# Finishing three output tiles on ScalarE and GpSimd, and one tile of products moved ahead of the last down quarter

## The diff under test

ScalarE multiplies by the inverse deviation (`scale`) and GpSimd adds the shift (`shift`) for three tiles: batch 2's tile 3 and the last batch's tiles 1 and 2. VectorE finishes the last batch's tiles 0 and 3. On TensorE, all of tile 1's products in the last batch now stand before `down_half(1, 1)`. ScalarE's copy of rows for tile 1 is moved ahead of `gelu_half(1, 0)`, and its copies for tiles 2 and 3 ahead of `gelu_half(1, 1)`. On VectorE, the residue of the last quarter (`lo_hidden_half(1, 1)`) and tile 0's finish move behind tile 1's `centre`. The last stores are issued in the order of tiles 0, 1, 3, 2.

```diff
--- before.py
+++ after.py
@@ -175,8 +175,8 @@
             return x_raw[:, b - 1, :, :].rearrange("q k s -> q (k s)").rearrange("q (t h) -> q t h", h=H)
 
 
-        SHARED_T = 1
-        LAST_ON_DVE = [t for t in range(TT) if t != SHARED_T]
+        SHARED = [(LAST - 1, 3), (LAST, 1), (LAST, 2)]
+        LAST_ON_DVE = [0, 3]
 
         block = ctx.enter_context(nc.Block())
 
@@ -216,7 +216,11 @@
             def store(b):
                 for c in range(2):
                     ts = slice(2 * c, 2 * c + 2)
-                    sp.wait_ge(norm_done, TT * b + 2 * c + 2)
+                    if (b, 2 * c + 1) in SHARED:
+                        sp.wait_ge(norm_done, TT * b + 2 * c + 1)
+                        sp.wait_ge(shifted, SHARED.index((b, 2 * c + 1)) + 1)
+                    else:
+                        sp.wait_ge(norm_done, TT * b + 2 * c + 2)
                     sp.dma_start(out_rows[b, :, ts, :], result[:, b % 2, ts, :]).then_inc(stored[b][c], DMA)
 
 
@@ -248,11 +252,11 @@
             load_rows(LAST)
             for b in range(1, LAST):
                 store(b)
-            for t in range(TT):
-                if t == SHARED_T:
-                    sp.wait_ge(shifted, 1)
-                else:
+            for t in (0, 1, 3, 2):
+                if t in LAST_ON_DVE:
                     sp.wait_ge(last_norm_done, LAST_ON_DVE.index(t) + 1)
+                else:
+                    sp.wait_ge(shifted, SHARED.index((LAST, t)) + 1)
                 sp.dma_start(out_rows[LAST, :, t, :], result[:, LAST % 2, t, :]).then_inc(stored_last[t], DMA)
 
             for b in range(LAST):
@@ -283,6 +287,11 @@
                 pool.wait_ge(var_done, TT * b + t1)
                 nc.gpsimd.tensor_tensor(rstd[:, b % 2, t0:t1], var_eps[:, b % 2, t0:t1], minus_half[:, t0:t1],
                                         ALU.pow).then_inc(rstd_done, t1 - t0)
+
+            def shift(b, t):
+                pool.wait_ge(scaled, SHARED.index((b, t)) + 1)
+                nc.gpsimd.tensor_tensor(result[:, b % 2, t, :], result[:, b % 2, t, :], ln_gb[:, b, 1, :],
+                                        ALU.add).then_inc(shifted, 1)
 
             nc.gpsimd.memset(ident[:], 0.0).then_inc(ident_zero, 1)
             nc.gpsimd.memset(minus_half[:], -0.5).then_inc(half_done, 1)
@@ -325,12 +334,13 @@
                     lo_wd(b + 1, 1)
                     inverse_std(b, 0, 2)
                     inverse_std(b, 2, TT)
-            for t in range(3):
-                inverse_std(LAST, t, t + 1)
-            pool.wait_ge(scaled, 1)
-            nc.gpsimd.tensor_tensor(result[:, LAST % 2, SHARED_T, :], result[:, LAST % 2, SHARED_T, :],
-                                    ln_gb[:, LAST, 1, :], ALU.add).then_inc(shifted, 1)
+            shift(LAST - 1, 3)
+            inverse_std(LAST, 0, 1)
+            inverse_std(LAST, 1, 2)
+            shift(LAST, 1)
+            inverse_std(LAST, 2, 3)
             inverse_std(LAST, 3, TT)
+            shift(LAST, 2)
 
         @block.scalar
         def _(act):
@@ -353,7 +363,10 @@
 
             def copy_rows(b, t):
                 act.wait_ge(rows_in[b], DMA)
-                act.wait_ge(norm_done, TT * (b - 1) + t + 1)
+                if (b - 1, t) in SHARED:
+                    act.wait_ge(scaled, SHARED.index((b - 1, t)) + 1)
+                else:
+                    act.wait_ge(norm_done, TT * (b - 1) + t + 1)
                 nc.scalar.activation(y_ps[:, t, :], rows_of(b)[:, t, :], ACT.Copy).then_inc(copied, 1)
 
             def gelu(b, j):
@@ -371,6 +384,13 @@
                                      bias=bias_down(LAST, j)).then_inc(hid_hi_done, 1)
                 nc.scalar.activation(hid_ps[:, q, j, 0:S // 2], hid_ps[:, q, j, 0:S // 2], ACT.Gelu,
                                      bias=bias_down(LAST, j)).then_inc(hid_done, 1)
+
+            def scale(b, t):
+                act.wait_ge(rstd_done, TT * b + t + 1)
+                act.wait_ge(centred, TT * b + t + 1)
+                act.wait_ge(stored[b - 2][t // 2], DMA)
+                nc.scalar.activation(result[:, b % 2, t, :], y_ps[:, t, :], ACT.Copy,
+                                     scale=rstd[:, b % 2, t:t + 1]).then_inc(scaled, 1)
 
             for c in range(2):
                 act.dma_start(x_raw[:, 0, HALF * c:HALF * (c + 1), :], x_cols[0, c]).then_inc(x_in[0][c], DMA)
@@ -408,15 +428,14 @@
             gelu_half(0, 0)
             gelu_half(0, 1)
             copy_rows(LAST, 0)
+            copy_rows(LAST, 1)
             gelu_half(1, 0)
-            copy_rows(LAST, 1)
-            gelu_half(1, 1)
+            scale(LAST - 1, 3)
             copy_rows(LAST, 2)
             copy_rows(LAST, 3)
-            act.wait_ge(rstd_done, TT * LAST + SHARED_T + 1)
-            act.wait_ge(centred, TT * LAST + SHARED_T + 1)
-            nc.scalar.activation(result[:, LAST % 2, SHARED_T, :], y_ps[:, SHARED_T, :], ACT.Copy,
-                                 scale=rstd[:, LAST % 2, SHARED_T:SHARED_T + 1]).then_inc(scaled, 1)
+            gelu_half(1, 1)
+            scale(LAST, 1)
+            scale(LAST, 2)
 
         @block.vector
         def _(dve):
@@ -535,16 +554,17 @@
                     lo_hidden(b + 1, 1)
                 else:
                     lo_hidden_half(1, 0)
-                finish(b, 3)
+                if (b, 3) not in SHARED:
+                    finish(b, 3)
             for t in range(TT):
                 tile_stats(LAST, t)
                 moments(LAST, t)
                 shift_var(LAST, t, t + 1)
                 centre(LAST, t)
-                if t in LAST_ON_DVE:
-                    finish(LAST, t)
-                if t == 0:
+                if t == 1:
                     lo_hidden_half(1, 1)
+                    finish(LAST, 0)
+            finish(LAST, 3)
 
         @block.tensor
         def _(pe):
@@ -710,11 +730,10 @@
             down_half(0, 0)
             down_half(0, 1)
             down_half(1, 0)
-            up(LAST, 0, 0)
-            up(LAST, 0, 1)
+            for t in range(2):
+                for j in range(JT):
+                    up(LAST, t, j)
             down_half(1, 1)
-            up(LAST, 1, 0)
-            up(LAST, 1, 1)
             for t in range(2, TT):
                 for j in range(JT):
                     up(LAST, t, j)
```

More of the change, by code:

```diff
@@ L250, in _ @@
                 store(b)
-            for t in range(TT):
-                if t == SHARED_T:
-                    sp.wait_ge(shifted, 1)
+            for t in (0, 1, 3, 2):
+                if t in LAST_ON_DVE:
+                    sp.wait_ge(last_norm_done, LAST_ON_DVE.index(t) + 1)
                 else:
-                    sp.wait_ge(last_norm_done, LAST_ON_DVE.index(t) + 1)
+                    sp.wait_ge(shifted, SHARED.index((LAST, t)) + 1)
                 sp.dma_start(out_rows[LAST, :, t, :], result[:, LAST % 2, t, :]).then_inc(stored_last[t], DMA)
```

## What the kernel has to compute

```python
Wd, bd, Wu, bu = W_down[stream], b_down[stream], W_up[stream], b_up[stream]
g, b = ln_w[stream], ln_b[stream]
h = jnp.einsum('bsh,bhk->bsk', hidden_states, Wd) + bd[:, None, :]
h = jax.nn.gelu(h, approximate=False)
h = jnp.einsum('bsk,bkh->bsh', h, Wu) + bu[:, None, :]
h = residual + h
mean = jnp.mean(h, axis=-1, keepdims=True)
var = jnp.mean(jnp.square(h - mean), axis=-1, keepdims=True)
h = (h - mean) * jax.lax.rsqrt(var + LN_EPS)
return h * g[:, None, :] + b[:, None, :]
```

## Where the time went without the edit

| | us |
|---|---|
| median of 3 runs (67.34 to 67.76) | 67.52 |
| the profiled execution, its own time | 67.25 |
| its span in the trace | 65.5 |
| PE (TensorE) busy | 55.1 (84%) |
| DVE (VectorE) busy | 52.1 (79%) |
| ACT (ScalarE) busy | 32.4 (49%) |
| POOL (GpSimd) busy | 41.2 (63%) |

### One profiled run, no edit

The page is one execution under the profiler, slowest core; times in us unless marked ns, Lnnn a source line. Parts: engine busy times, 40 slices in busy tenths (PEclk is TensorE's granted clock), DMA queues, the critical chain, the costliest instruction groups (busy, mean ns, idle before and its releaser), DMA issues. The chain is left out here.

```text
span 65.5 us, 910 instructions
## 1 busy us (share of the span) xinstructions
PE 55.1 (84%) x254; PEld 43.7 (67%) x254; DVE 52.1 (79%) x103; ACT 32.4 (49%) x51; POOL 41.2 (63%) x50
## 2 busy tenths in 40 slices
PE   0999799978799999999999999999999999950000
PEld 0989446845588888878888888789996787820000
DVE  0049999799099996979998597999999999999900
ACT  0160036999811429999900999950469146040000
POOL 5600052059999759999999999999479111336300
PEclk9999999999999999999999999999999999999985
DMA  0898999279999999999999999994005234400850
GB/s 0 272 373 234 259 313 388 93 181 424 295 375 445 417 402 423 415 413 435 391 414 403 413 408 448 395 413 180 30 0 222 98 137 183 160 0 0 300 183 8
DMA packets 5058, 17.92 MB, mean 273 GB/s; under 512 B 694, under 2 KB 694, under 8 KB 4668
## 3 DMA queue, kind: packets, MB, share of 16 engines
q1 hardware_dynamic: 4608, 16.80, 66.8%
q10 hardware_dynamic: 444, 1.06, 4.5%
HBM read 13.66 MB, written 4.19 MB: 272 GB/s over the span
## 5 line engine op out<-in xcount | busy, mean ns | idle before, releaser
L650 PE MATMUL y_ps<-wu_lo,hid_hi 128*128 128x512 f32 x32 | 12.6, 399 | 0.7 <-POOL wu_lo L279 0.7
L643 PE MATMUL y_ps<-wu_hi,hid_hi 128*128 128x512 f32 x32 | 12.7, 398 | 0.4 <-ACT wu_hi L352 0.4
L268 POOL TENSOR_TENSOR x_lo<-x_raw,x_hi 128x512 fp32r<-128x512 f32 x10 | 12.9, 1319 | 0.0
L279 POOL TENSOR_TENSOR wu_lo<-w_raw,wu_hi 128x512 fp32r<-128x512 f32 x8 | 10.6, 1349 | 3.6 <-ACT wu_hi L352 3.6
L284 POOL TENSOR_TENSOR rstd<-var_eps,minus_half 128x2 f32<-128x2 f32 (+1 forms) x10 | 6.4, 644 | 9.5 <-DVE var_eps L453 9.5
L674 PE MATMUL y_ps<-wu_hi,hid_lo 128*128 128x512 f32 x32 | 12.0, 391 | 0.0
L445 DVE BATCH_NORM_STATS2 stats<-y_ps 128x6 f32<-128x512 f32 x16 | 10.5, 685 | 1.8 <-PE y_ps L674 1.8
L462 DVE SCALAR_TENSOR_TENSOR y_ps<-y_ps,mean_var,ln_gb 128x512 f32<-128x512 f32 x16 | 11.4, 748 | 0.0
L472 DVE SCALAR_TENSOR_TENSOR result<-y_ps,rstd,ln_gb 128x512 f32<-128x512 f32 x15 | 10.9, 746 | 0.4 <-POOL rstd L284 0.2
L596 PE MATMUL hid_ps<-x_hi,wd_hi 128*128 128x512 f32 x20 | 8.2, 409 | 0.0
L274 POOL TENSOR_TENSOR wd_lo<-w_raw,wd_hi 128x512 fp32r<-128x512 f32 x6 | 7.9, 1319 | 0.0
(11 more groups left out here) (51 smaller groups left out, 91.9 us busy)
## 6 DMA issues: line engine op xcount, KB each, us to landing
x_raw<-x_cols SPq DMA_DIRECT2D x6, 512.0 KB, 7.9
x_raw<-x_rows SPq DMA_DIRECT2D x3, 1024.0 KB, 11.8
out<-result SPq DMA_DIRECT2D x6, 512.0 KB, 7.7
w_raw<-weights SPq DMA_DIRECT2D x4, 512.0 KB, 9.2
ln_gb<-ln_rows SPq DMA_DIRECT2D x4, 512.0 KB, 14.1
w_raw<-weights SPq DMA_DIRECT2D x3, 516.0 KB, 10.7
x_raw<-x_cols ACTq DMA_DIRECT2D x2, 512.0 KB, 3.7
out<-result SPq DMA_DIRECT2D x4, 256.0 KB, 2.5
```

What stands on the lines that cost most here:

```text
L268: nc.gpsimd.tensor_tensor(x_lo[:, b % 2, k, :], x_raw[:, b, k, :], x_hi[:, b % 2, k, :].bitcast(F32), ALU.subtract).then_inc(x_lo_done, 1)
L279: nc.gpsimd.tensor_tensor(wu_lo[:, b % 2, j, :], raw_wu(b, j, j + 1)[:, 0, :], wu_hi[:, b % 2, j, :].bitcast(F32), ALU.subtract).then_inc( ...
L643: nc.tensor.matmul(y_ps[:, t, :], hid_hi[:, p, j, t * P:(t + 1) * P], wu_hi[:, p, j, :], start=False, stop=False, skip_group_check=True)
L650: nc.tensor.matmul(y_ps[:, t, :], hid_hi[:, p, j, t * P:(t + 1) * P], wu_lo[:, p, j, :], start=False, stop=False, skip_group_check=True)
```

## Timing with the edit

New time over old: 0.9918, so faster.

The changed kernel takes 66.9 us (median of 4 runs, 66.87 to 66.96) against 67.48 us for the kernel before (4 runs, 67.34 to 67.76). The ratio is 0.9918, with a 95% interval of 0.9891 to 0.9944: 0.58 us, or 0.8%, faster. The times given here are medians of all runs of a kernel, while the ratios leave out single executions in which the chip was in a slower state, so a ratio can differ a little from the quotient of two medians.

The account below looks back on a forecast made before the run. The prediction took VectorE's chain through the last batch's four tiles, then the last store, to set the end; the arithmetic ending 0.74 us earlier gave 67.52 - 0.74 = 66.8 us, range 66.35 to 67.35.

Parts of the forecast that it names:

- The arithmetic of the last batch: VectorE and GpSimd tail: last arithmetic, GpSimd's shift of tile 2, ends at about 61.55 us, 0.74 us ahead of 62.29.
- The stores: Last stores, tiles 3 and 2: issued 0.4 us apart; earlier ones as close landed within 2.9 us, no cost booked.
- Tile 2's finish: Last batch, VectorE: removing this finish and the 0.18 us wait before it shortens the 3.7 us stretch by 0.85 us.
- Batch 2's tile: Tile 3's finish (0.74 us) leaves VectorE before the last batch; most of the gain is idled away awaiting the Gelu.
- the later Gelu: Last down quarter: tile 1's products go first, so its Gelu ends about 1.6 us later, at about 55.8 us.
- The other side: Longer ScalarE and GpSimd route, late Gelu holding TensorE and VectorE another microsecond: about 68.2 us; chance of over 1% slower 0.09.

## Looking back

### Why the prediction held on the time and missed on where it came from

The main cause of the measured gain is the one operation that left VectorE at the end of batch 2, the finish of that batch's tile 3. With that tile alone moved, the kernel before took 66.37 us against 67.39 (ratio 0.9846, interval 0.9799 to 0.9893). With everything changed but that tile, it took 67.2 us against 67.4 (ratio 1.0, interval 0.9964 to 1.0035). Once that tile is moved, the rest of the change adds nothing: counted from the start of batch 2's tile 2 finish, the last VectorE operation that all kernels share, the last store landed at 14.03 us before, at 13.33 with the tile alone and at 13.47 with the whole change. Without that tile, the traces still give the rest 0.33 us (13.70), which the timing does not show.

**The arithmetic of the last batch: right in its steps, and closer in its sum than it earned.** The prediction followed VectorE through the tail: the residue held for a Gelu that ends near 55.8 us, tile 2's statistics at 56.95, the last inverse deviation near 59.8, VectorE's last finish to 61.2, and GpSimd's shift of tile 2 as the last arithmetic, to 61.55. The trace shows the residue at 55.90 behind a wait of 0.34 us, then 56.91, 59.77, 61.19 and 61.54. The end of the arithmetic moved by 0.75 us for 0.74 forecast. That these meet to the hundredth is luck: the profiled execution of the changed kernel reached the shared finish 0.14 us later (51.12 for 50.98 us). Counted from there the arithmetic ends 0.89 us earlier (10.42 for 11.31), 0.15 more than forecast. The difference lies ahead of tile 2's statistics: the prediction gave the residue and tile 0's finish 0.4 and 0.7 us where they took 1.01 together, and the residue, counted so, started 0.09 us sooner than assumed.

**The stores: the step that was mis-sized.** The prediction let the last two stores go out 0.4 us apart at no cost, since before two stores had gone out as closely and landed within 2.9 us. They did go out 0.37 us apart, and the last one landed in 3.0 us, where the lone last store of the kernel before had landed in 2.7. So 0.72 us at the issue became 0.42 us at the landing. The 2.9 us was the evidence and was read as harmless: of the last batch's four stores before, the fastest took 2.3 us and the median was 2.5, and the 2.9 belonged to the second of a pair. With tile 3's store left out of the changed kernel, the last one landed in 2.4 us, and the kernel took 66.29 us. With this cost of 0.3 us alone in the sum, the forecast would have been 67.1. The two misses work against each other: 0.89 us at the arithmetic less 0.3 at the store is 0.59, and 0.58 was measured. By forecasting 66.8 the prediction also gave the larger chance (0.53) to a gain of over 1%; the measured gain is 0.8%.

**Tile 2's finish: the credit was misplaced.** The sum booked 0.85 us on taking this finish and the wait ahead of it off VectorE. VectorE did gain that: from tile 2's statistics to the end of its last finish it took 4.28 us, for 5.12 before. But 0.35 us of it went because the tile now takes the way through ScalarE and then GpSimd, where its shift stands behind tile 3's inverse deviation, and ends that much after VectorE. What was left, about 0.5 us at the end of the arithmetic, went into the store that runs beside tile 3's. With the tile back on VectorE the arithmetic ended at 62.01 instead of 61.54 us, the lone last store landed at 64.63 instead of 64.59, and the kernel took 66.78 us (ratio 0.9897, interval 0.9865 to 0.9928): no slower than the changed kernel.

**Batch 2's tile: the mechanism was right, and its cause is the change itself.** The prediction had most of this 0.74 us idled away behind the later Gelu. In the changed kernel that is so: putting the tile back cost VectorE 0.22 us at tile 2's statistics. But it is the new order that idles it. Moving tile 1's products ahead of the last down quarter puts that Gelu later (its second pass ends at 55.87, for 54.14 before). With the order of before and this tile alone moved, 0.52 us of the 0.66 that the finish holds VectorE up arrive. Counted from the shared finish, tile 2's statistics start at 6.19 us before, 6.00 with the new order alone, 5.67 with the tile alone and 5.80 with both: each helps by itself, and the order costs 0.13 once the tile is gone. The end of the arithmetic shows the same 0.13 us (10.80 and 10.93). With all three tiles moved, the order costs nothing at the end of the arithmetic: in the order of before VectorE is 0.15 us ahead at tile 2's statistics, but GpSimd is still busy with tile 1's shift, and the arithmetic ends at 10.43 for 10.42. That kernel took 66.63 us, and the changed kernel 66.9; the intervals of their ratios (0.9818 to 0.9913, and 0.9891 to 0.9944) overlap, and no cause is shown for a difference.

**The other side** (68.2 us, with the late Gelu holding TensorE and VectorE for another microsecond) did not come near: VectorE waited 0.34 us for it, once.

### What to carry to other kernels

At the end of a kernel, the number to move is the landing of the last store, not the end of the last arithmetic. The last two stores here became ready 0.37 us apart, while each needs 0.7 us of all the DMA engines, and the second landed as if it had waited for the first. An operation moved to another engine so that two results finish at nearly the same moment can therefore buy little, and a spread of landings among equal stores (2.3 to 2.9 us in the kernel before) is the sign to look for.

When work leaves the engine that sets the pace, check by the trace which of its next waits becomes the binding one. Here a reordering that helped the loaded VectorE a little turned into its first wait once it was less loaded, so the parts of such a change are worth timing one by one: one part alone (66.37 us, 0.9846 of the kernel before) did at least as well as all of them (66.9 us, 0.9918).

Before two traces are compared by their times, look for the last operation that both share. Here kernels that are equal up to that point reached it up to 0.5 us apart (at 50.77 and 51.29 us), and a lag of 0.14 us made the forecast of the arithmetic look exact to 0.01 us.

### What the runs showed of the hardware

A store of 256 KB has three parts in these traces: the time from the issue to the first packet, the packets, and the time up to the landing. The DMA engines of the changed kernel from 61.2 to 65.2 us, in 40 slices of 0.1 us:

```profile
DMA  0000000039999899999979900000000000000000
```

Tile 3's store is issued at 61.22 us, the first packets move near 62.0, 0.8 us later; the last ones of the pair end near 63.5, and the last landing is at 64.59, 1.1 us later. The Trainium skill, in "DMA: Bandwidth & Descriptors", section "Anatomy of one DMA — SWDGE (gpsimd) path", says of transfers issued from GpSimd that most of the fixed cost is the confirmation that the last byte has landed, and not the setup. For these stores, issued from the Sync queue, the trace leans the same way, but less strongly: 1.1 us behind the packets and 0.8 ahead of them.

While the packets of the changed kernel's last two stores move, the DMA engines have a busy share of 1.04 (62.25 to 62.75 us) and 1.09 (62.75 to 63.25 us) and move 397 and 361 GB/s; a share of 1 is all 16 engines busy, so there is no room left in which a second store could run beside the first. The same page of the Trainium skill, under "Specifications", gives 435 GB/s as the ceiling of the fabric. The stores stay below it, but in the middle of the kernels single slices of 1.6 us show 448 GB/s (before) and 440 GB/s (changed). There the measurement is 1 to 3% above the stated figure, and it decides.

The granted clock of TensorE fell from 1.00 to 0.50, that is from 2.4 to 1.2 GHz, some time behind its last product. In the changed kernel that product started at 58.10 us; the clock was 1.00 from 60.0 to 60.5 us, 0.85 in the next half microsecond and 0.50 from 61.0 us on. In the kernel before, the last product started at 57.81 us, and the clock was still 0.96 from 63.0 to 63.5 us and 0.50 behind that. Nothing on TensorE was left to do, and VectorE's finish took 0.75 us under either clock (at 61.54 us in the kernel before, under 1.00; at 60.72 us under 0.50 in the kernel with batch 2's tile alone moved). So the lower mean clock of the changed kernel's profile (0.967, for 0.984 before) cost no time that these rows show.
